# Waiting for each indirect transfer to land before the next: a two-layer transformer with expert dispatch on one core

**Profile.** The page is one execution under the profiler, slowest core; times in us unless marked ns, Lnnn a source line. Parts: engine busy times, 40 slices in busy tenths (PEclk is TensorE's granted clock), DMA queues, the critical chain, the costliest instruction groups (busy, mean ns, idle before and its releaser), DMA issues. The chain is left out here.

```text
span 718.0 us, 12172 instructions
## 1 busy us (share of the span) xinstructions
PE 636.0 (89%) x3917; PEld 403.8 (56%) x3917; DVE 507.3 (71%) x1298; ACT 390.0 (54%) x859; POOL 331.9 (46%) x363
## 2 busy tenths in 40 slices
PE   8998897999869979897999998997889998899985
PEld 4665566889858779774362656733233253454341
DVE  6577987852866252588898433598888865989897
ACT  2342214886553457553678884864666755575400
POOL 5112188226077645567766100265646227307824
PEclk9999999999997999998999998999999999999988
DMA  8200142677775969899448458313551437332211
GB/s 345 79 1 0 49 149 85 228 221 246 244 243 152 309 199 313 270 302 266 151 134 200 135 108 286 111 49 90 112 89 46 74 85 150 103 126 56 62 31 29
DMA packets 47422, 106.42 MB, mean 148 GB/s; under 512 B 7440, under 2 KB 22608, under 8 KB 45824
## 3 DMA queue, kind: packets, MB, share of 16 engines
q1 hardware_dynamic: 41808, 94.82, 44.8%
q0 software_dynamic: 5120, 10.50, 5.1%
q10 hardware_dynamic: 432, 0.34, 0.2%
HBM read 80.26 MB, written 25.17 MB: 147 GB/s over the span
## 5 line engine op out<-in xcount | busy, mean ns | idle before, releaser
L1206 DVE TENSOR_REDUCE mxs<-PS 128x2 f32<-128x1024 f32 x128 | 151.8, 1220 | 61.1 <-PE PS L1549 60.4
L874 ACT ACTIVATE bufa<-PS 128x512 f32<-128x512 f32 x256 | 141.4, 600 | 68.7 <-PE PS L1565 65.6
L833 ACT ACTIVATE bufb<-PS,bufb 128x128 f32<-128x128 f32 x368 | 104.4, 374 | 74.1 <-PE PS L1514 73.6
L1514 PE MATMUL PS<-bufb 128*128 128x128 f32 x736 | 104.0, 288 | 5.5 <-DMA bufb<-in_experts_dram 5.4
L1514 PEld LDWEIGHTS PS<-bufb 128*128 128x128 f32 x736 | 95.5, 202 | 15.3 <-issue 11.3
L1522 PE MATMUL PS<-bufb 128*128 128x128 f32 x736 | 102.1, 286 | 1.9 <-ACT bufb L833 1.8
L1522 PEld LDWEIGHTS PS<-bufb 128*128 128x128 f32 x736 | 94.7, 201 | 7.5 <-ACT bufb L833 4.1
L1565 PE MATMUL PS<-stk 108*128 108x512 bf16 x256 | 89.4, 391 | 6.6 <-ACT bufa L874 3.5
L689 POOL DMA_INDIRECT slots_in<-bufb x64 | 63.6, 994 | 56.5 <-DVE bufb L1152 38.5
L1549 PE MATMUL PS<-stk 96*128 96x512 bf16 x256 | 79.5, 394 | 10.2 <-DVE mxs L1206 8.4
L700 POOL DMA_INDIRECT bufb<-slots_out,bufb x64 | 62.6, 979 | 44.7 <-issue 44.6
(11 more groups left out here) (301 smaller groups left out, 1012.6 us busy)
## 6 DMA issues: line engine op xcount, KB each, us to landing
bufb<-in_experts_dram SPq DMA_DIRECT2D x92, 514.0 KB, 4.9
slots_out<-bufb SPq DMA_DIRECT2D x30, 256.0 KB, 4.6
stk<-split SPq DMA_DIRECT2D x56, 128.0 KB, 7.8
bufb<-slots_in SPq DMA_DIRECT2D x25, 256.0 KB, 3.3
split<-terms SPq DMA_DIRECT2D x8, 768.0 KB
slots_in<-hb SPq DMA_DIRECT2D x2, 1536.0 KB, 9.0
stk<-split SPq DMA_DIRECT2D x8, 384.0 KB, 4.6
X<-in_x_dram SPq DMA_DIRECT2D x4, 512.0 KB, 6.3
```

Source lines behind the costliest of these rows:

```text
L833: last = nc.scalar.activation(hs[:, n % HR, fc, :], ps[:, P * fc:P * fc + P], ACT.Gelu_apprx_tanh, bias=ws[:, n % WR, F + fc:F + fc + 1])
L874: nc.scalar.activation(probs[:, i % PR, j, :], psum("s2", i, j), ACT.Exp, scale=DH1 ** -0.5)\
L1206: nc.vector.tensor_reduce(mxs[:, gr % 2, 2 * j:2 * j + 2, h], psum("s1", i, j).rearrange("p (c n) -> p c n", c=2), axis=AX.X, op=ALU.max)\
L1514: last = nc.tensor.matmul(ps[:, P * fc:P * fc + P], ws[:, n % WR, P * fc:P * fc + P], xq[:, q % 2, P * x:P * x + P], start=True, stop=True)
```

**Old kernel.**

| what | value |
|---|---|
| median of 3 runs | 719.19 us (718.31 to 721.4) |
| the profiled execution's own time | 719.71 us |
| its span in the trace | 718.0 us |
| TensorE matmul / VectorE / ScalarE / GpSimd busy | 89% / 71% / 54% / 46% |
| mean granted TensorE clock | 0.962 |
| scatter streams of the first layer begin at (four pairs) | 86.7, 156.4, 224.6, 315.8 us |
| gather streams of the first layer begin at (four pairs) | 199.9, 274.5, 344.3 us, and the last one's final transfer begins at 486.2 us |
| scatter and gather of the last layer | 587.8 to 606.9 us, 647.3 to 666.7 us (first to last start) |

**Computes.**

```python
x = L0_attn_x                                        # (8, 512, 128)
h = _layernorm(x) * (1 + ca) + sa
x = x + ga * _L0_attn_ref(h, ...)                    # linear attention, 16 heads
h = _layernorm(x) * (1 + cb) + sb
x = x + gb * _L0_ffn_ref(h, ...)                     # top 2 of 8 experts, 128 -> 512 -> 128, gelu
h = _layernorm(x) * (1 + ca) + sa
x = x + ga * _L1_attn_ref(h, ...)                    # softmax attention, 8 heads
h = _layernorm(x) * (1 + cb) + sb
x = x + gb * _L1_ffn_ref(h, ...)                     # top 1 of 8 experts, 128 -> 128

# _L0_ffn_ref, the gate and the experts
logits = jnp.einsum('bnd,ed->bne', xn, Wg)
probs = jax.nn.softmax(logits, axis=-1)
top1 = jnp.argmax(probs, axis=-1)
masked = jnp.where(jax.nn.one_hot(top1, 8, dtype=bool), -jnp.inf, probs)
top2 = jnp.argmax(masked, axis=-1)
# for each expert e: out += gate[e] * (gelu(xn @ W1[e] + b1[e]) @ W2[e] + b2[e])
```

**Modification.** Ahead of each indirect transfer of a stream but its first, GpSimd waits for the semaphore that the transfer before it raises by 16 when it has landed. The transfers, their number and order, and all other engines' work stay as they are. Where a norm stands between two groups of four transfers, the wait is ahead of the next group's first transfer.

```diff
@@ kind "bsc" (scatter, first layer)
                     for x in range(4 * j, 4 * j + 4):
+                        if x:
+                            p.wait_ge(sc_out, 256 * i + 16 * x)
                         k, t = divmod(x, NT)
                         nc.gpsimd.indirect_dma_start(
@@ kind "bga" (gather, first layer)
                     for x in range(4 * j, 4 * j + 4):
+                        if x:
+                            p.wait_ge(ga_in[(x - 1) // 4], 64 * i + 16 * ((x - 1) % 4 + 1))
                         t, k = divmod(x, 2)
                         nc.gpsimd.indirect_dma_start(
@@ kind "rsc" (scatter, last layer)
                     for x in range(4 * j, 4 * j + 4):
+                        if x:
+                            p.wait_ge(r_sc, 16 * x)
                         k, t = divmod(x, NT)
                         nc.gpsimd.indirect_dma_start(
@@ kind "rga" (gather, last layer)
                     for x in range(4 * j, 4 * j + 4):
+                        if x:
+                            p.wait_ge(r_ga[(x - 1) // 8], 16 * ((x - 1) % 8 + 1))
                         k, t = divmod(x, NT)
                         nc.gpsimd.indirect_dma_start(
```

**Estimate beforehand.** It took TensorE as busiest at 89%, but standing still when slots or gathered rows are late. Exposed stream growth, 24 + 5 + 80 + 10 + 10 + 22 = 151 us, on 719 us gave 870 us; range 815 to 930 us.

**Outcome.** The kernel now needs 38.3% more time.

The median went from 718.44 us to 994.22 us: 276 us more. The ratio is 1.3835, with a 95% interval of 1.3794 to 1.3876. The forecast of 870 us, with 815 and 930 us named as its ends, had the direction and was 124 us short; the measured time lies beyond its upper end.

The account below looks back on a forecast made before the run.

Parts of the forecast that it names:

- The period of a link: GpSimd's ten streams: period grows from 1.26 to 2.9 us, so 24.6 us per stream, about 246 us for all ten.
- How much of it is hidden: Whole kernel: of about 246 us of stream growth, 151 us lie on the path.
- the first scatter: First scatter stream: on the path, as VectorE already waits for scattered slots and gathered rows; 24 us.
- the second: Second scatter stream: delays the second pair's tiles and the first gather, mostly hidden behind expert work; 5 us.
- the five streams in the middle: GpSimd from 200 to 364 us: 123 us more, about 100 us after idle time, 20 us absorbed; 80 us.
- the fourth gather: Fourth gather stream: blocks VectorE within the attention loop; 10 us.
- the last layer's scatter: The router's last scatter stream: 10 us on the path.
- its gather and the end: Last gather stream: runs straight into the closing reductions at 667.7 us; 22 us.
- GpSimd's idle times of 12.5 and 10.9 us: GpSimd between 200 and 364 us: idle time subtracted from the five streams' 123 us, leaving about 100 us.
- TensorE's other work: Five streams from 200 to 364 us: 20 us absorbed where TensorE has other batches' work; named the uncertain term.
- The rival of no slowdown: Chained transfers meet an empty queue, land soon after issue, the rest hides behind TensorE's work: 719 us; chance of same 0.01.

**Why the prediction had the direction right and the size wrong.**

**The cause, by a clean part and a stretched part.** The change makes each indirect transfer of GpSimd wait until the one before it has landed. Its ten streams of sixteen transfers stood on the path of the whole kernel, and chaining them lengthened them from 204.9 to 488.0 us in sum, while the rest of the span went from 513.1 to 505.4 us. That is the whole loss of 275 us of span. Of the 283.1 us, the plain landing makes 204 us: undisturbed scatters moved from 1.26 to 2.49 us apart and gathers to 2.75 us (0.95 us of issue and 1.80 us of wait), times 75 links each. The other 79 us are, in the main, landings that took longer than that: GpSimd's waits for landings add up to 326.2 us over 147 links, of which the plain 1.53 and 1.80 us make 245 us.

**The period of a link.** A link is one transfer and the wait for its landing. I had said: landing 2.6 us plus 0.3 us, so 2.9 us, and 24.6 us for a stream, 246 us for ten. The mechanism held. The undisturbed links came out a little cheaper (2.49 and 2.75 us) and the disturbed ones dearer, so a stream grew by 28.3 us on average, and the ten by 283 us. This term was 37 us of the 124 us short, as stretched landings had been left out of its sum; weight loads that stretch landings had been named only as the way to 930 us.

Three windows of the changed kernel (us, length, busy times of PE, PEld, DVE, ACT and POOL, granted clock of TensorE, DMA share, GB/s), the first two within the third scatter, the third in the last four gathers of the second gather stream:

```profile
316.00:332.00 16.00, 10.10 (x67) 8.56 (x67) 0.00 (x0) 4.92 (x18) 3.21 (x4) 0.72 0.71 237
332.00:357.00 25.00, 0.00 (x0) 0.00 (x0) 0.00 (x0) 1.14 (x4) 10.54 (x15) 0.56 0.08 26
...
425.80:450.00 24.20, 13.28 (x75) 12.63 (x75) 5.82 (x27) 6.21 (x20) 3.80 (x4) 0.64 0.96 277
```

Its timeline of GpSimd in them:

```profile
322.76 0.96 POOL L691 DMA_INDIRECT slots_in<-bufb  x1 [3.44 <-DMA slots_in<-bufb]
329.20 0.96 POOL L691 DMA_INDIRECT slots_in<-bufb  x1 [5.49 <-DMA slots_in<-bufb]
...
334.88 0.96 POOL L691 DMA_INDIRECT slots_in<-bufb  x1 [1.53 <-DMA slots_in<-bufb]
...
432.68 0.94 POOL L704 DMA_INDIRECT bufb<-slots_out,bufb  x1 [5.88 <-DMA bufb<-slots_out,bufb]
442.11 0.94 POOL L704 DMA_INDIRECT bufb<-slots_out,bufb  x1 [8.50 <-DMA bufb<-slots_out,bufb]
448.15 0.94 POOL L704 DMA_INDIRECT bufb<-slots_out,bufb  x1 [5.10 <-DMA bufb<-slots_out,bufb]
```

With the DMA engines 96% busy a link waits 5 to 8.5 us, with them 71% busy up to 5.5 us, and with them 8% busy 1.5 us. I had read 2.6 us as the landing everywhere; a median hides such tails, and a chain pays their sum. The tail was there before as well: gathers of the first layer took up to 6.7 us to land in the kernel before, but nothing waited for each of them alone. With the bytes of the expert weights' loads cut to an eighth, chained and unchained kernel took 943.48 and 708.29 us, so the chain cost 235 us in place of 276 us. About 40 us of the stretching is thus due to the bytes of the weight loads, by a single run of each. The number of packets was not cut, so what they cost whatever their size isn't in these 40 us. The rest falls, in the stretch looked at, beside loads of the attention stacks; that these cause it was not tested.

The Trainium skill, "DMA: Bandwidth & Descriptors", section "Anatomy of one DMA — SWDGE (gpsimd) path", puts a fixed cost of about 2.0 us and bytes over 436e3 on a transfer issued by GpSimd; for one of these of 64 KB that would be an estimated 2.15 us. This case's trace agrees for scatters, with a median landing of 2.2 us; gathers lie above it, at 2.6 us. The same page, section "Queues, rings and completion order", says that each DMA engine takes turns between the queues that have work for it, a packet at a time; the 2.2 us beside engines 8% busy and the 5 to 8.5 us waits beside busy ones fit that, though no run here looked into the turns themselves.

**How much of it is hidden. This step failed.** I had counted 151 us of 246 us as lying on the path, and 95 us as absorbed by other work. Measured, the path took 275 us of 283 us, so 8 us were absorbed; these are the other 87 us of the 124 us. Term by term, by how much later the next stream starts: the first scatter cost 26.6 us (24 forecast), the second 24.7 us (5), the five streams in the middle 145.5 us (80), the fourth gather 25.3 us (10), the last layer's scatter 24.7 us (10), its gather and the end 26.1 us (22). The remaining 2.5 us lie ahead of the first stream. The terms called exposed were about right, and every term called partly hidden was too small.

I had taken GpSimd's idle times of 12.5 and 10.9 us between its streams for slack of 23 us. They gave 4 us: the one before the second gather stream went from 12.52 to 11.78 us, the other, before a split of attention terms, from 10.93 to 7.33 us. Those ahead of the last scatter and the last gather stayed as they were. Before:

```profile
587.77 1.11 POOL L721 DMA_INDIRECT slots_in<-bufb  x1 [26.12 <-DVE bufb L1306]
...
647.26 1.07 POOL L729 DMA_INDIRECT bufb<-slots_out,bufb  x1 [19.34 <-DMA slots_out<-bufb]
```

After:

```profile
812.40 1.11 POOL L727 DMA_INDIRECT slots_in<-bufb  x1 [26.05 <-DVE bufb L1314]
...
896.51 1.07 POOL L737 DMA_INDIRECT bufb<-slots_out,bufb  x1 [19.33 <-DMA slots_out<-bufb]
```

They moved along in time, as GpSimd waits there for results that depend on the streams ahead. For the last gather the chain of the changed kernel shows it (start, us, what): the last scatter lands, the slots are loaded, TensorE, VectorE and ScalarE work on them, the results are stored, and the gather starts.

```profile
860.22 2.23 DMA slots_in<-bufb
862.46 2.75 DMA bufb<-slots_in
...
893.70 2.04 DMA slots_out<-bufb
895.77 0.74 issue
896.51 2.65 DMA bufb<-slots_out,bufb
```

For the earlier streams it is read from the kernels' code and from the lateness, and was not followed step by step. All pairs' normalised rows go through one buffer, and VectorE fills it for a pair only when the scatters of the pair before have landed; the router, and with it that pair's scatter, come behind.

I had also trusted TensorE's other work to cover a late stream. Busy times in the stretch of the first gather and the third scatter, before and after (same columns as in the windows above):

```profile
199.90:245.00 45.10, 35.84 (x247) 31.31 (x245) 24.86 (x92) 20.56 (x60) 33.79 (x33) 0.89 0.69 223
```

```profile
253.70:355.80 102.10, 46.10 (x311) 40.45 (x310) 24.59 (x92) 26.83 (x80) 33.26 (x33) 0.72 0.37 117
```

Before, TensorE has 247 matmuls for 45.1 us; after, 311 for 102.1 us, and its idle time there grows from 9.3 to 56.0 us. It found 64 more matmuls to do in 57 us more, so its fixed list held little work that needs none of the slots on their way. The waits tell the same (us in total, times, longest us): TensorE, for the rows that it transposes for the router, and the loading queue of SyncE, for scattered slots. Before:

```profile
PE PS L1471 <- DVE bufb L985: 9.9, 4, 4.1
...
SPq L527 <- DMA slots_in<-bufb: 34.4, 4, 20.8
```

After:

```profile
PE PS L1479 <- DVE bufb L993: 65.8, 4, 35.9
...
SPq L527 <- DMA slots_in<-bufb: 126.1, 4, 43.4
```

**Hiding by kind.** With only the first layer's scatters chained the kernel took 833.75 us, with only its gathers 842.53 us, with only the last layer's two streams 768.48 us. So each kind is exposed by itself: their losses add up to 289 us, against 276 us together. In these three runs, as in a run that allows two transfers in flight at a time and in the kernels before and after, the span outside the streams was 505 to 515 us. To within 10 us, every microsecond of stream was a microsecond of kernel, in runs from 718 to 994 us. This was measured for longer streams only; that shorter ones would save as much is not shown, as TensorE is 89% busy in the kernel before.

**The rival of no slowdown.** I had named chained transfers that meet an empty queue, land right behind their 0.96 us of issue and leave the period nearly as it was. They don't: with one in flight and the DMA engines 8% busy, a scatter still took 2.2 us to land, and the period went from 1.26 to 2.49 us. What does bring the old period back, where landings are plain, is a second transfer in flight, with each waiting for the landing of the one before the last. With that the kernel took 798.14 us, not the 750 us expected: the streams grew by 76.5 us, and the waits of 3.74 and 6.33 us in its trace are stretched landings. How many would have to be in flight to hide those was not tried.

**TensorE's clock.** The mean granted clock fell from 0.962 to 0.834, and the same 3917 matmuls were busy for 675.3 us in place of 636.0 us. Between its two levels of 1.2 and 2.4 GHz it was low where TensorE had stood idle: 0.56 on average from 332 to 357 us, without a matmul, and 0.50, the lower level throughout, from 450 to 463 us, with matmuls busy for 6.6 of 13 us. It isn't the cause of the 275 us: the span outside the streams did not grow.

```profile
450.00:463.00 13.00, 6.58 (x17) 4.04 (x18) 11.07 (x35) 0.13 (x1) 6.10 (x10) 0.50 0.03 13
```

**What to carry to other kernels.**

Before counting idle time between two blocks of an engine as slack, look at what ends it: if the producer depends on the block ahead, it moves along and absorbs little or nothing; the lateness of each block's start against the growth of all blocks ahead shows at once which it is. A chain of small transfers costs its number of links times the landing less the issue interval, and the landing has to be taken where the DMA engines are busy, from the tail and not from the median. To throttle such a stream, keep more than one in flight, each slot with a semaphore of its own: two in flight gave back 196 of 276 us here.

**What the runs showed of the hardware.**

A semaphore wait on GpSimd that is met by the time it is reached costs nothing visible: with two transfers in flight, scatters behind such a wait left 1.26 us apart, the same as with no wait. A scatter's chained period, 2.49 us, is its landing of 2.2 us and about 0.26 us to the next issue. A landing of an indirect transfer of 64 KB reached 10.3 us at most in the changed kernel, against a median of 2.2 us, and with the weight loads' bytes cut to an eighth still 8.5 us.
